# A fused attention and expert layer on one core: scores in two copies, a second top-k that starts on 28 of 52 columns, limb products in one instruction, and new instruction orders

**Profile.** The page is one execution under the profiler, slowest core; times in us unless marked ns, Lnnn a source line. Parts: engine busy times, 40 slices in busy tenths (PEclk is TensorE's granted clock), DMA queues, the critical chain, the costliest instruction groups (busy, mean ns, idle before and its releaser), DMA issues.

```text
span 736.7 us, 19887 instructions
## 1 busy us (share of the span) xinstructions
PE 646.4 (88%) x5653; PEld 500.3 (68%) x5653; DVE 654.6 (89%) x5536; ACT 512.9 (70%) x958; POOL 338.4 (46%) x470
## 2 busy tenths in 40 slices
PE   4798999878888989899999999999999897988776
PEld 3577677657766767677777777777777675765554
DVE  1547899999999999999999999999999999899961
ACT  4776775878776577778778778678678675456531
POOL 2113543545545335653653653653643635235644
PEclk9998999999999879989889889889889898699987
DMA  7300000000000000000000000000000000000000
GB/s 183 124 1 1 2 2 6 5 1 5 6 3 1 3 1 1 5 7 2 4 6 4 3 6 4 4 5 6 1 5 6 2 5 1 5 6 5 1 6 12
DMA packets 9928, 8.44 MB, mean 11 GB/s; under 512 B 2389, under 2 KB 8762, under 8 KB 9690
## 3 DMA queue, kind: packets, MB, share of 16 engines
q1 hardware_dynamic: 9818, 7.16, 3.5%
HBM read 5.63 MB, written 1.52 MB: 10 GB/s over the span
## 4 chain that ended last, share of the span: by engine, by line
DVE 43%; PE 22%; issue 12%; ACT 12%; POOL 6%; POOLq 0%; ACTq 0%; DVEq 0%
DVE idx L1701 7%; DVE rest L1691 7%; DVE top L1686 5%; DVE ohlo L1804 5%; PE wide L421 4%; POOL qks L2228 4%; DVE idx L1706 4%; PE wide L361 3%; DVE top L1696 3%; PE hist L472 3%; PE mid L370 3%; DVE ctop L1762 3%; DVE crest L1768 2%; DVE wh L1807 2%; ACT L962 2%
## 5 line engine op out<-in xcount | busy, mean ns | idle before, releaser
L2228 POOL TENSOR_TENSOR qks<-exs,poss 128x1024 f32<-128x1024 f32 x24 | 57.9, 2414 | 146.5 <-DVE wh L1807 82.3
L1804 DVE TENSOR_SCALAR ohlo<-kt 128x256 bf16<-128x256 bf16 x768 | 106.5, 241 | 0.0
L1701 DVE FIND_INDEX8 idx<-top,scs 128x8 uint32<-128x64 f32 x384 | 76.0, 226 | 0.0
L1706 DVE FIND_INDEX8 idx<-top,rest 128x8 uint32<-128x64 f32 x384 | 75.8, 230 | 0.0
L1691 DVE MATCH_REPLACE8 rest<-top,scs 128x64 f32<-128x64 f32 x384 | 75.5, 215 | 0.2 <-issue 0.2
L2261 POOL TENSOR_TENSOR cell<-sv 128x64 f32<-128x64 f32 (+1 forms) x144 | 58.7, 443 | 26.6 <-issue 23.0
L472 PE MATMUL hist<-wh,ohlo 128*128 128x48 bf16 x1536 | 52.1, 191 | 11.2 <-ACT hs L1075 6.9
L472 PEld LDWEIGHTS hist<-wh,ohlo 128*128 128x128 bf16 x1536 | 48.5, 101 | 17.5 <-issue 10.3
L1075 ACT ACTIVATE hs<-hist 128x384 f32<-128x384 f32 x96 | 41.2, 481 | 25.1 <-PE hist L472 25.1
L1686 DVE MAX8 top<-scs 128x8 f32<-128x64 f32 x384 | 52.7, 213 | 4.0 <-ACT scs L1025 3.8
L344 PE MATMUL wide<-hnTs,wqk 128*128 128x128 f32 x384 | 51.9, 293 | 2.8 <-ACT hnTs L948 2.7
(11 more groups left out here) (196 smaller groups left out, 1934.3 us busy)
## 6 DMA issues: line engine op xcount, KB each, us to landing
hs<-in_xT_dram SPq DMA_DIRECT2D x1, 1536.0 KB
out_dram<-out_sb SPq DMA_DIRECT2D x93, 16.0 KB, 1.5
h_all<-in_txt_dram SPq DMA_DIRECT2D x4, 240.0 KB, 4.4
wqk<-in_wqkT_dram SPq DMA_DIRECT2D x1, 512.0 KB, 3.6
wtok<-in_tok_wT_dram SPq DMA_DIRECT2D x1, 384.0 KB
h_all<-in_txt_dram SPq DMA_DIRECT2D x4, 64.0 KB, 2.0
wv<-in_wvT_dram SPq DMA_DIRECT2D x1, 256.0 KB, 4.2
fwq<-in_ffn_wq_dram SPq DMA_DIRECT2D x1, 256.0 KB
```

Of the source, the lines that this page charges most:

```text
L1701: last = V.max_index(idx[:, n, 0:8], top[:, n, 0:8], scs[:, n, :])
L1706: last = V.max_index(idx[:, n, 8:16], top[:, n, 8:16], rest[:, n, :])
L1804: V.tensor_scalar(ohlo[:, :, i, :], lo, i - MIDDLE, None, ALU.is_equal)
L2228: G.tensor_tensor(qks[:].rearrange("p c i -> p (c i)"), exs[:], poss[:], ALU.add).then_inc(S["qk"], 1)
```

**Starting point.**

| | us |
|---|---|
| median of 3 runs (738.46 to 739.76) | 739.56 |
| the profiled execution's own time | 738.51 |
| its span, first to last instruction | 736.7 |
| TensorE busy | 646.4 |
| VectorE busy | 654.6 |
| ScalarE busy | 512.9 |
| GpSimd busy | 338.4 |

**Reference program.**

```python
h = concat([patches(x) @ w.T + b, txt], axis=1)               # 32 x 93 x 128
# attention: q, k = elu(.)+1, state += v k^T along the first axis, out = state @ q
h = h + layer_norm(hn + SCALE * outs @ Wo.T) * gamma + beta   # hn = layernorm(h)
# experts, 8 heads, on hidden = layernorm(h):
q = layernorm(hidden @ Wq.T + bq) * ln_g + ln_b               # 8 heads of 64
s0, s1 = l2norm(q0) @ l2norm(keys0).T, l2norm(q1) @ l2norm(keys1).T   # 64 scores each
sc0, ix0 = top_k(s0, 16); sc1, ix1 = top_k(s1, 16)            # 16 lists of 64 a token
cs = sc0[..., :, None] + sc1[..., None, :]                    # 256 sums
ci = ix0[..., :, None] + ix1[..., None, :]
fs, pos = top_k(cs, 16); fi = take(ci, pos); w = softmax(fs)  # second top-k
act = gelu(einsum('bsd,bshkd->bshk', hidden, expert_down[fi]))
h = h + einsum('bshk,bshko->bso', act * w, expert_up[fi])
```

**Change tried.** Five things. The scores get two copies, used by tiles in turn. The cells are renumbered so that the best 8 of a head lie in the first 28 of its 52; the first MAX8 and the first MATCH_REPLACE8 of the second top-k run on those 28, and ScalarE copies the other 24 (`late`), which the next MAX8 waits for. The three products of limbs and one-hot code become one instruction. Four small matmuls of the variance become one transpose of a copy that ScalarE makes (`vars_`). Two buffers go (exp is formed in place, the sum of limbs has one buffer). All engines' orders are new; shown is VectorE's loop and TensorE's, the rest is cut.

```diff
-CELLS = [(4, 4, 1, 1, 0), (1, 15, 0, 1, 5), (0, 1, 0, 16, 20), (1, 1, 1, 7, 36), (2, 2, 1, 4, 43), (4, 1, 2, 1, 51)]
+CELLS = [(1, 15, 0, 1, 5), (0, 1, 0, 16, 20), (1, 1, 1, 3, 0), (2, 2, 1, 1, 3), (1, 1, 6, 2, 36), (6, 2, 1, 1, 38),
+         (1, 1, 4, 2, 41), (4, 2, 1, 1, 43), (2, 2, 2, 3, 45), (4, 1, 2, 1, 51)]
+EARLY = 28
...
-        scs = sb("scs", [P, LISTS, PK])
+        scs = sb("scs", [P, 2, LISTS, PK])
...
             def norms_ps(t, *prior):
                 pe.wait_ge(S["vsq"], t + 1)
                 empty(pe, prior)
+                mm(small[:, 3, 0:NH], vars_[:], ident[0:NH, 0:NH], start=True, stop=True)
                 for c in range(CH):
-                    mm(small[:, 3, 2 * c:2 * c + 2], sqs[:, c, :], i8[:, 0, 0:2], start=True, stop=True)
                     last = mm(small[:, 3, 8 + 4 * c:12 + 4 * c], vsqs[:, c, :], i4[:], start=True, stop=True)
...
             def neg(t):
                 act.wait_ge(S["qk_ps"], t + 1)
+                reuse(act, S["qk"], t)
...
             def exp(t):
                 act.wait_ge(S["neg"], t + 1)
-                reuse(act, S["qk"], t)
-                A(exs[:], negs[:], ACT.Exp, scale=-1.0).then_inc(S["exp"], 1)
+                A(negs[:], negs[:], ACT.Exp, scale=-1.0).then_inc(S["exp"], 1)
...
             def sigma(t):
                 act.wait_ge(S["var_ps"], t + 1)
+                A(vars_[:], small[0:NH, 3, :], ACT.Identity, bias=eps[0:NH, :])
...
             def scores(t):
                 act.wait_ge(S["scores_ps"], t + 1)
-                reuse(act, S["idxa0"], t)
-                reuse(act, S["idxa1"], t)
-                reuse(act, S["resta1"], t)
-                A(scs[:].rearrange("p l e -> p (l e)"), wf, ACT.Copy).then_inc(S["scores"], 1)
+                reuse(act, S["idxa0"], t - 1)
+                reuse(act, S["idxa1"], t - 1)
+                reuse(act, S["resta0"], t - 1)
+                reuse(act, S["resta1"], t - 1)
+                A(scs[:, t % 2].rearrange("p l e -> p (l e)"), wf, ACT.Copy).then_inc(S["scores"], 1)
...
+            def late(t):
+                act.wait_ge(S["cells"], t + 1)
+                reuse(act, S["blast"], t)
+                A(crest[:, :, EARLY:NCELL], cell[:, t % 2, 0, :, EARLY:NCELL], ACT.Copy).then_inc(S["late"], 1)
...
             def besta(t):
...
-                    last = V.max(ctop[:, h, 0:8], cell[:, t % 2, 0, h, :])
+                    last = V.max(ctop[:, h, 0:8], cell[:, t % 2, 0, h, 0:EARLY])
...
             def brest(t):
...
-                    last = V.match_replace(crest[:, h, :], ctop[:, h, 0:8], cell[:, t % 2, 0, h, :], LOW)
+                    last = V.match_replace(crest[:, h, 0:EARLY], ctop[:, h, 0:8], cell[:, t % 2, 0, h, 0:EARLY], LOW)
...
             def bestb(t):
                 dve.wait_ge(S["brest"], t + 1)
-                reuse(dve, S["ctexp"], t)
+                dve.wait_ge(S["late"], t + 1)
...
             def one_hot(t):
...
-                for s in range(SPLIT):
-                    last = V.tensor_tensor(wh[:, s], k[:, 2 + s:3 + s].broadcast_to([P, HI, 2 * P]), ohhi[:], ALU.mult)
+                last = V.tensor_tensor(
+                    wh[:],
+                    k[:, 2:2 + SPLIT].rearrange("p s (o t) -> p s o t", o=1).broadcast_to([P, SPLIT, HI, 2 * P]),
+                    ohhi[:].rearrange("p (o i) t -> p o i t", o=1).broadcast_to([P, SPLIT, HI, 2 * P]), ALU.mult)
...
```

More of the change, by code:

```diff
@@ L508, in _ @@
             at_ps(0, "pos", 0)
-            wg()
+            warm(4, small[:].rearrange("p a b -> p (a b)"), "hnT", 0)
             ot_ps(0, "v", 0)
@@ L539, in _ @@
             hnT_ps(2, "yn", 1)
+            warm(4, fifth[:], "bclT", 0)
+            qk_ps(2, "scores", 0)
             pe.wait_ge(S["ld_dn"], 16 * len(DOWN_LOADS))
@@ L571, in _ @@
             kt1(0, "bclT", 0)
[L572 to L573 removed]
+            qc_ps(3, "v", 4)
             kt2(0)
[L575 to L577 removed]
             kt3(0)
[L579 to L586, removed]
@@ L587, in _ @@
-            hn2T_ps(3, "ngm", 2)
+            at_ps(4, "pos", 4)
+            var_ps(3, "ngm", 2)
+            vTa_ps(3, "vsq", 2)
+            ot_ps(4, "sq", 3)
+            vTb_ps(3)
+            attn_ps(4, "sigma", 3)
             pe.wait_ge(S["wgc"], 1)
-            pe.wait_ge(S["tokc"], 1)
-            hist1(0, "hs2", 0)
-            qc_ps(3, "v", 4)
+            hist1(0, "tokc", 0)
+            scores_ps(3, "at", 4)
+            hnT_ps(5, "yn", 4)
+            hist2(0, "hs1", 0)
             kt1(1, "ktA3", 0)
-            ot_ps(4, "sq", 3)
+            qk_ps(5, "scores", 3)
@@ L607, in _ @@
-            qk_ps(5, "scores", 3)
-            v_ps(5, "ot", 4)
-            warm(5, fifth[:], "ktA3", 1)
-            out_ps(1, "hnT", 5)
+            hn2T_ps(4, "outc", 0)
+            v_ps(5, "ot", 4)
+            norms_ps(3, "hn2T", 4)
+            at_ps(5, "pos", 5)
+            warm(6, hist[:, 0, :], "hs2", 0)
+            ot_ps(5, "v", 5)
+            hist1(1, "hs2", 0)
+            qc_ps(4, "ot", 5)
+            hist2(1, "hs1", 1)
+            var_ps(4, "ngm", 3)
             inner_ps(2, "gelu", 1)
-            hn2T_ps(4, "outc", 1)
@@ L633, in _ @@
+            hist1(2, "hs2", 1)
+            scores_ps(5, "at", 6)
             hnT_ps(7, "yn", 6)
-            hist1(2, "hs2", 2)
-            qk_ps(7, "at", 6)
-            hn2T_ps(5, "hnT", 7)
+            hist2(2, "hs1", 2)
+            qk_ps(7, "scores", 5)
+            out_ps(1, "hnT", 7)
             v_ps(7, "ot", 6)
+            inner_ps(3, "vsq", 5)
+            norms_ps(5, "outc", 1)
+            warm(3, fifth[:], "ktA3", 2)
+            at_ps(7, "pos", 7)
+            out_ps(2, "ngm", 5)
@@ L638, in _ @@
+            ot_ps(7, "v", 7)
+            hn2T_ps(6, "outc", 2)
+            qc_ps(6, "ot", 7)
+            vTa_ps(6, "gelu", 3)
+            var_ps(6, "hn2T", 6)
             kt1(3, "ktA3", 2)
-            qc_ps(5, "v", 7)
+            vTb_ps(6)
+            attn_ps(7, "sigma", 6)
+            scores_ps(6, "at", 7)
             kt2(3)
-            out_ps(2, "hn2T", 5)
+            hnT_ps(8, "yn", 7)
+            warm(5, hist[:, 0, :], "hs2", 2)
+            qk_ps(8, "scores", 6)
             kt3(3)
-            at_ps(7, "pos", 7)
@@ L692, in _ @@
-            var_ps(8, "ngm", 7)
-            ot_ps(10, "sq", 8)
+            v_ps(8, "sq", 6)
+            hn2T_ps(7, "hnT", 8)
+            warm(4, hist[:, 0, :], "hs2", 2)
+            norms_ps(6, "hn2T", 7)
+            qc_ps(7, "v", 8)
+            vTa_ps(7, "vsq", 6)
+            kt1(4, "ktA3", 3)
+            at_ps(8, "pos", 8)
+            var_ps(7, "ngm", 6)
+            kt2(4)
+            ot_ps(8, "sq", 7)
+            vTb_ps(7)
+            kt3(4)
+            attn_ps(8, "sigma", 7)
@@ new lines, in _ @@
+            hist1(3, "hs2", 2)
+            scores_ps(7, "at", 8)
+            hnT_ps(9, "yn", 8)
+            hist2(3, "hs1", 3)
+            qk_ps(9, "scores", 7)
+            norms_ps(7, "hnT", 9)
+            warm(11, mid[:], "ot", 8)
+            hist1(4, "hs2", 3)
+            v_ps(9, "ot", 8)
+            at_ps(9, "pos", 9)
+            hn2T_ps(8, "ngm", 7)
+            hist2(4, "hs1", 4)
+            ot_ps(9, "v", 9)
+            attn_ps(9, "hn2T", 8)
+            qc_ps(8, "ot", 9)
+            vTa_ps(8, "vsq", 7)
@@ L703, in _ @@
+            at_ps(10, "scores", 8)
+            var_ps(9, "ngm", 8)
+            ot_ps(10, "sq", 9)
             vTa_ps(9, "vsq", 8)
[L704 to L708, removed]
+            attn_ps(10, "sigma", 9)
+            vTb_ps(9)
+            hist1(5, "hs2", 4)
+            hnT_ps(11, "yn", 10)
+            qk_ps(11, "at", 10)
+            v_ps(11, "ot", 10)
+            out_ps(3, "hnT", 11)
@@ L722, in _ @@
[L722 to L739, removed]
+            for i in range(12, 24):
@@ L1146, in _ @@
             std3(1)
-            gelu(0)
+            vsq(0)
             hn2(1)
             neg(2)
-            hn2T(1)
+            exp(2)
             pos(2)
             v(2)
-            exp(2)
+            hn2T(1)
+            gelu(0)
             sq(1)
+            nstd(0)
+            at(2)
             sigma(1)
-            nstd(0)
             idx_f(0)
+            ot(2)
+            vT(1)
+            hn(3)
+            std2(2)
+            yn(2)
+            hnT(3)
             vsq(1)
-            vT(1)
-            at(2)
+            scores(1)
+            v(3)
+            std3(2)
+            late(0)
             es(0)
-            ot(2)
-            std2(2)
-            hn(3)
-            yn(2)
-            scores(1)
-            hnT(3)
-            act.wait_ge(S["set_pool"], 1)
-            sel(0)
-            std3(2)
-            ctexp(0)
+            hn2(2)
             neg(3)
@@ L1214, in _ @@
-            ot(4)
-            vT(3)
-            outc(0)
-            vsq(3)
-            hs2(1)
-            scores(3)
-            std2(4)
-            hn(5)
-            yn(4)
-            hs1(1)
-            hnT(5)
-            std3(4)
-            gelu(1)
```

(472 more changed lines are left out.)

1039 lines of the change are left out of this document (373 added, 666 removed).

**Outcome.** Faster: a run takes 1.6% less time than it did.

| | before | after |
|---|---|---|
| median, us | 739.01 (738.06 to 739.76, 4 runs) | 727.32 (726.38 to 729.42, 4 runs) |
| the profiled execution's own time, us | 738.51 | 727.27 |
| its span, us | 736.7 | 725.5 |
| VectorE busy, us | 654.6 | 643.2 |
| VectorE idle (span less busy), us | 82.1 | 82.3 |

The ratio is 0.9836, 95% interval 0.9811 to 0.9861: faster by 12 us. The span is 11.2 us shorter, VectorE's busy time 11.4 us, and its idle time is what it was. The forecast was 720 us.

What follows compares the result with a forecast made beforehand. VectorE was taken to bound the middle of the kernel. From 739.6 us, 15 us of shorter VectorE work and 5 us of less waiting for the output projection gave about 720 us, range 704 to 737.

Steps and rivals of the forecast that it cites:

- VectorE sets the pace: Middle of the kernel: VectorE works 96.52 of 100 us, other engines have room, so time taken from it shortens the kernel.
- The cuts are worth 15 us: VectorE's second top-k on fewer columns and one product instruction: 0.63 us a tile, 15 us over 24 tiles.
- The narrowing: First MAX8 and MATCH_REPLACE8 on 28 columns: 26 and 38 ns saved, eight times each, 0.51 us a tile.
- The product: One instruction on 3072 elements for three products: about 1.97 us instead of 2.1, 0.12 us less a tile.
- A quarter of the wait for the output projection: VectorE's only wait in the middle, 0.9 us a tile, shrinks by a quarter: 5 us over the kernel.
- The two add up: Whole kernel: 15 us from VectorE's cuts and 5 us of waiting both come off 739.6, giving about 720 us.
- The product might lose its fast pace: Strongest way to end slower: the four-dimensional product takes 3.3 us, the kernel about 756 us; slower at all 0.12.
- The added work lands where there is room: Copy of 24 columns and variance copy on ScalarE, four more GpSimd sums: off VectorE, both engines with room.

**Why the prediction held in direction and was 7 us too low.**

The main cause of the gain is VectorE's shorter work. With the old orders kept, and only the first half of the second top-k put on 28 columns and the products into one instruction, the kernel took 727.47 us beside 740.26 for the kernel before: 12.8 us (6.5 to 17.5 by the interval of the ratio), all that the whole change brings. VectorE's busy time is 642.0 us there and 643.2 in the changed kernel, against 654.6. The shares are not fixed, though: the orders without these cuts gave 6.2 us, and on top of the new orders the cuts gave only some 5 to 7.

Point by point, against the forecast of 720 us (727.32 measured):

- *VectorE sets the pace, so time taken from it comes off the end.* True for the old orders. In the new ones only in part: with 52 columns put back VectorE worked 9.2 us more and the kernel took 0.9843 of the time before, level with the changed kernel's 0.9836; with three products put back it worked 3.4 us more and the time did not rise (726.11 us, 0.9800); with both back it worked 12.6 us more and took 734.08 us, 0.9900.
- *The cuts are worth 15 us.* The busy time fell by 11.4 us, and by 12.6 against the same new kernel with both cuts undone (655.9). The narrowing was sized too large: 24 columns fewer took 28 ns off a MAX8 and 23 off a MATCH_REPLACE8, where 26 and 38 were carried on from the step between 64 and 52 columns. The product came out near (2.9 us forecast, 3.4 measured), by luck: both of its parts were too long. Three products took 1.90 us a tile, as they overlap, and not three times 0.696; one took 1.75 us and not 1.97, a figure whose slope mixed a TENSOR_SCALAR instruction with the TENSOR_TENSOR product. That one long instruction beats three short ones agrees with the Trainium skill, "VectorE: DVE Perf Modes", the section on the TRN2 errata, by which an operand in SBUF costs a fixed extra time per instruction; here the set of three takes 0.15 us longer than the one.
- *A quarter of the wait for the output projection comes back, 5 us, as about 20 us of other VectorE work and not 13 will stand between the one-hot pass and that wait.* The traces have 12.5 us and not 20 in the changed kernel, and 11.0 before. That was enough while the clock held: the output projection ended 11.7 to 12.7 us behind the one-hot pass, so VectorE came up to 0.8 us after it, where it had come some 0.9 us too early. Behind a fall of the clock it ended up to 15.9 us behind, and VectorE waited. The orders, fillers and copies without the cuts made the kernel 6.2 us faster, near the 5 by luck: VectorE's idle time shrank by 5.3 us in the loop and 4.5 in the tail, and grew by 5.1 in start and middle.
- *The two add up.* **This is the step that failed.** 12.8 and 6.2 us would have given about 720; together they gave 12. In the changed kernel VectorE still idles 82.3 us, as before (82.1). Some 4.4 us are lost at the start, on which the forecast put nothing, and 3.7 are won in the tail. In the loop the idle time went only from 9.7 to 8.3 us; with the orders alone it was 4.3, with the cuts alone 1.3. What ends VectorE's longest waits there is the output projection, late because TensorE fell to half its clock (0.51 granted from 464 to 471 us, the 1.2 GHz level). The two groups that follow took 1.98 and 3.78 us instead of 1.09 and 1.99, and VectorE waited up to 2.8 us. Four filler matmuls a tile, put ahead of the small matmuls of the norms, raised the loop's clock from 0.95 to 0.99, took those waits away and gave 720.59 us; taking the loop's seven fillers out lowered it to 0.90 and gave 735.12 us. The forecast treated fillers as TensorE time that can shrink and never priced the clock that they hold up. That the fillers won 6.7 us, about what the sum lacks, fits this account; that it is the same time is not shown.
- *The product might lose its fast pace and the kernel end at 756 us.* It did not.
- *The added work lands where there is room.* The copy of 24 columns held VectorE back once in the kernel, 0.2 us. Still, TensorE's wait ahead of the norms ends, in the new order, with ScalarE's copy of the finished output rows.

The Trainium skill, "TensorE: Matmul & The Clock Gate", the section on what is actually happening, says that the half rate is the rest state, that activity lifts it, and names 1.2 and 2.4 GHz as the two rates; the stretches read here show 0.51 and 1.00, and fillers moved the share between them both ways. The same page's section on oscillation describes a loop that falls back in every pass behind a wait for DMA; the kernel before fell back in every pass as well, as the last section shows, but TensorE waited for no transfer there.

Left open: what in TensorE's work ahead of a fall brings it. The changed kernel has tiles with the same gap and the same small matmuls with and without a fall, and fillers at one place also removed falls at another. Open too are what the two score copies bring by themselves (waits that ended with the scores were 3.8 us before and 1.7 after, which bounds little), and which of the new orders brought the 6.2 us.

**What to carry to other kernels.**

Gains from a shorter bottleneck and from a better order do not add when both end at the same next limit: before summing them, ask which engine VectorE would wait for once it is shorter, and at what clock that engine will run. A filler matmul is not slack to be trimmed by the busy share: read the granted clock of the stretch, see which matmuls each fall hits and who waits for them, and try fillers ahead of these. Four a tile cost nothing here, as VectorE asked for TensorE's result later than it came even with them. A slope over 12 columns is a poor guide to 24 more, and the time of one instruction is not its share of a row of them: three of 696 ns took 1.90 us.

**What the runs showed of the hardware.**

In the kernel before the fall of the clock came once in every tile, ten tiles in a row, and in step with the loop. Four stretches of its trace that start 27.3 us apart, and the rest of the last pass (columns: bounds, length, busy time of TensorE, its weight loads, VectorE, ScalarE, GpSimd, granted clock, DMA):

```profile
324.60:331.40 6.80, 6.12 (x64) 4.66 (x66) 6.80 (x68) 4.01 (x7) 5.58 (x6) 0.51 0.01 4
351.90:358.70 6.80, 5.97 (x64) 4.41 (x65) 6.80 (x67) 4.18 (x6) 5.88 (x6) 0.51 0.00 1
379.20:386.00 6.80, 6.06 (x63) 4.51 (x64) 6.80 (x68) 4.33 (x7) 6.03 (x6) 0.51 0.00 1
406.50:413.30 6.80, 6.11 (x64) 4.56 (x65) 6.80 (x67) 4.40 (x7) 6.13 (x6) 0.51 0.01 4
413.30:433.80 20.50, 19.82 (x171) 15.85 (x167) 19.61 (x164) 16.56 (x33) 7.73 (x14) 1.00 0.02 5
```

From 406.5 to 433.8 us VectorE works 26.41 of 27.3 us: the 0.9 us that it waits in each tile goes with this stretch at half clock, in which attention matmuls run. Here the clock falls while the norms run, matmuls of 2 and 4 columns (0.57 granted from 406.5 to 407.1 us), ahead of TensorE's next wait of 0.69 us and not behind it. With VectorE's work shortened in the old orders (and the copy of 24 columns on ScalarE) the loop ran at a clock of 0.94 instead of 0.88, and VectorE idled 1.3 instead of 9.7 us between 327 and 600 us. The falls are fewer or shorter there, not gone: at two levels, 0.94 means half clock in about 12% of the stretch and 0.88 in 24%, an estimate from these two figures. That a shorter VectorE loop would also halve TensorE's time at half clock was not foreseen; why it does was not tested.
